# A four-layer graph network: one aggregate moved to the raw matrix, and the last aggregate and its tail taken in parts

**Profiler page.** How to read it: one execution, slowest core, us unless ns; L and a number is a source line. 1 busy time by engine, 2 the same in 40 slices (tenths; PEclk the granted TensorE clock), 3 DMA queues, 4 the chain that set the end, 5 groups by cost and what they waited for, 6 DMA issues and landing times.

```text
span 729.1 us, 9904 instructions
## 1 busy us (share of the span) xinstructions
PE 708.1 (97%) x4196; PEld 548.5 (75%) x4196; DVE 313.6 (43%) x532; ACT 278.6 (38%) x460; POOL 107.5 (15%) x113
## 2 busy tenths in 40 slices
PE   6889999999999999999999999999999999999996
PEld 1358888888557888888766788888855788888885
DVE  5674222522777221441567532232276743134213
ACT  5543322523455421441455432243255543125212
POOL 0351001000325100100035400100023520010000
PEclk9998999999999999999999999999999999999999
DMA  9850000000536000000153400000034000000000
GB/s 347 295 202 16 0 1 1 1 1 0 206 103 242 1 1 1 1 0 1 62 200 131 160 1 1 0 1 1 1 116 145 17 0 1 1 1 1 1 0 30
DMA packets 10108, 41.70 MB, mean 57 GB/s; under 512 B 2384, under 2 KB 2512, under 8 KB 5968
## 3 DMA queue, kind: packets, MB, share of 16 engines
q1 hardware_dynamic: 10064, 41.06, 15.7%
HBM read 38.96 MB, written 2.10 MB: 56 GB/s over the span
## 4 chain that ended last, share of the span: by engine, by line
PE 87%; DVE 6%; DMA 3%; ACT 2%; POOL 1%; issue 1%; SPq 0%; DVEq 0%
PE agg L891 67%; PE agg L861 6%; PE agg L783 4%; PE den L783 4%; DVE a_lo L577 3%; DMA raw<-adj_t 3%; PE den L770 3%; PE den L757 2%; POOL ln_d L362 1%; PE den L796 1%; DVE ln_q L648 1%; PE agg L808 1%; ACT work L468 1%; DVE work L642 0%; DVE xn L672 0%
## 5 line engine op out<-in xcount | busy, mean ns | idle before, releaser
L891 PE MATMUL agg<-a_hi,stat 128*128 128x512 f32 x1152 | 362.1, 394 | 0.8 <-DVE stat L583 0.8
L891 PEld LDWEIGHTS agg<-a_hi,stat 128*128 128x128 f32 x1152 | 212.8, 188 | 53.5 <-issue 8.1
L891 PE MATMUL agg<-a_lo,stat 128*128 128x512 f32 x640 | 240.3, 390 | 1.0 <-DVE a_lo L577 1.0
L891 PEld LDWEIGHTS agg<-a_lo,stat 128*128 128x128 f32 x640 | 120.1, 188 | 29.4 <-issue 3.2
L453 ACT ACTIVATE work<-agg 128x512 f32<-128x512 f32 x80 | 46.8, 596 | 181.6 <-PE agg L891 181.6
L891 PE MATMUL agg<-a_hi,xstat 128*128 128x512 f32 x256 | 102.0, 398 | 3.1 <-DVE xstat L583 3.1
L891 PE MATMUL agg<-a_lo,xstat 128*128 128x512 f32 x256 | 102.0, 398 | 0.0
L577 DVE TENSOR_TENSOR a_lo<-raw,a_hi 128x2048 fp32r<-128x2048 f32 x32 | 79.7, 2510 | 24.8 <-ACT a_hi L423 24.6
L600 DVE TENSOR_TENSOR work<-den,bias 128x512 f32<-128x512 f32 x32 | 22.2, 693 | 142.1 <-PE den L783 142.1
L511 ACT ACTIVATE stat<-work 128x512 fp32r<-128x512 f32 x64 | 40.5, 633 | 87.9 <-DVE work L600 87.9
L861 PE MATMUL agg<-raw,x_in 128*64 128x512 f32 x256 | 60.8, 617 | 9.6 <-DMA raw<-adj_t 9.6
(11 more groups left out here) (63 smaller groups left out, 552.6 us busy)
## 6 DMA issues: line engine op xcount, KB each, us to landing
raw<-adj_t SPq DMA_DIRECT2D x32, 1024.0 KB, 5.8
x_in<-x SPq DMA_DIRECT2D x8, 256.0 KB, 6.0
node_in<-x_feat SPq DMA_DIRECT2D x16, 128.0 KB, 6.1
out<-spare SPq DMA_DIRECT2D x8, 256.0 KB, 2.0
w_whole<-whole SPq DMA_DIRECT2D x1, 352.0 KB, 10.1
bias<-biases SPq DMA_DIRECT2D x1, 352.0 KB, 10.4
work<-weights SPq DMA_DIRECT2D x1, 320.0 KB, 11.2
mk<-mask SPq DMA_DIRECT2D x8, 4.0 KB, 7.2
```

What stands on the lines that cost most here:

```text
L891: ins = nc.tensor.matmul(agg[s][:, cols(h)], stationary[:, c, at], src[s][:, c, cols(h)], start=(c == 0 and i == 0), stop=(c == CH - 1 and ...
```

**Old kernel.**

| what | value |
|---|---|
| median of 3 runs | 730.47 us (729.5 to 731.51) |
| profiled execution, its own time | 730.89 us |
| its span in the trace | 729.1 us |
| PE busy | 708.1 us (97%) |
| DVE, ACT, POOL busy | 313.6, 278.6, 107.5 us |
| chain that ended last, by engine | PE 87%, DVE 6%, DMA 3%, ACT 2%, POOL 1%, issue 1% |
| its largest lines | PE agg L891 67%, PE agg L861 6%, PE agg L783 4%, PE den L783 4%, DVE a_lo L577 3%, PE den L770 3% |

**Reference program.**

```python
def L0(h):                      # k = 0
    node_in = concat([h, adj @ h])
    return tanh(node_in @ W1 + b1) @ W2 + b2
def L1(h):                      # k = 1
    return adj @ (h @ weight) + bias
def L2(h):                      # k = 2, 3, 4
    h = h @ W_embed
    for i in range(3):
        h = relu(adj @ (h @ Wl[i] + bl[i]))
    return (h @ W_proj + b_proj) * mask
def L3(h):                      # k = 5, 6, 7: the same form with W0, W1, W2, Wout
    ...
for L in (L0, L1, L2, L3):
    x = layernorm(x + L(x))     # over the 64 features
```

**Patch.** Aggregate (1, 1) takes its features unsplit from `xn` and the matrix from `raw`, as aggregate 0 does; its dense layer is the paired one, and its biased residual is written to `x_in[1]`. DVE makes `a_lo` of the second batch one slot at a time between the norms (0, 1), (1, 0) and (1, 1). The dense layers of (1, 0), (1, 1) and k = 4 stand at other places. In the last pair, aggregate (7, 1) is taken in three parts of 4, 2 and 2 chunks of nodes, each with its own dense layer, norm and store. The first part has each product as two matmuls of 64 rows, into two banks of PSUM; ACT copies one sum, DVE adds the other, and ACT applies the relu.

```diff
-DENSE_AT |= {(0, 0): (4, 6), (0, 1): (5, 12), (7, 1): (6, 6), (1, 0): (5, 16), (1, 1): (5, 16)}
+DENSE_AT |= {(0, 0): (4, 6), (0, 1): (5, 12), (7, 1): (6, 6), (1, 0): (4, 4), (1, 1): (6, 6), (4, 0): (8, 8), (4, 1): (8, 8)}
...
+ON_RAW = ((0, 0), (0, 1), (1, 1))
...
+PARTS = [(0, HC), (HC, HC + 2), (HC + 2, CH)]
...
+        def last_agg(p):
+            return (agg[1][:, 0:HALF], agg[1][:, HALF:HALF + 2 * P], agg[0][:, 0:2 * P])[p]
+        def last_den(p):
+            return (den[1][:, 0:HC * D], den[1][:, HALF:HALF + 2 * D], den[0][:, 0:2 * D])[p]
...
+            return x_in[s] if (k, s) == (1, 1) else xn[s]
...
+            def store_parts(u):
+                for p, (c0, c1) in enumerate(PARTS):
+                    sp.wait_ge(ln_scaled[1], n_node(7, 0, u) + p)
+                    sp.dma_start(out[batch(1, u), :, c0:c1, :], spare[:, c0:c1, :]).then_inc(out_stored, 16)
...
+                if (k, s) in ON_RAW:
+                    act.wait_ge(agg_done[s], n_agg(k, 1, u))
+                    nc.scalar.activation(work[s][:, 0:HALF], agg[s][:, 0:HALF], ACT.Copy).then_inc(work_ready[s], 2)
+                    return
...
+            def last_refill(u, p):
+                c0, c1 = PARTS[p]
+                if p == 0:
+                    act.wait_ge(agg_done[1], n_agg(7, 0, u) + 1)
+                    nc.scalar.activation(work[1][:, 0:HALF], last_agg(0), ACT.Copy).then_inc(row_copied, 1)
+                    act.wait_ge(rows_summed, 1)
+                else:
+                    act.wait_ge(agg_done[1], n_agg(7, 0, u) + p + 1)
+                nc.scalar.activation(work[1][:, c0 * P:c1 * P], work[1][:, c0 * P:c1 * P] if p == 0 else last_agg(p),
+                                     ACT.Relu).then_inc(work_ready[1], 1)
...
-                    for s in range(2):
-                        finish(7, s, u)
-                        norm(7, s, u)
+                    finish(7, 0, u)
+                    norm(7, 0, u)
+                    act.wait_ge(ln_scaled[0], n_node(7, 1, u))
+                    last_refill(u, 0)
+                    last_refill(u, 1)
+                    last_norm(u, 0)
+                    last_norm(u, 1)
+                    last_refill(u, 2)
+                    last_norm(u, 2)
...
-                if k < 7:
+                if k < 7 and (k + 1, s) not in ON_RAW:
...
-                if not begins(u):
-                    split_adj(1, u, range(1, 2))
                 norm(0, 1, u)
-                split_adj(1, u, range(1 if begins(u) else 2, SLOTS))
-                for k, s in ORDER[2:-2]:
+                split_adj(1, u, range(1, 2))
+                norm(1, 0, u)
+                split_adj(1, u, range(2, 3))
+                norm(1, 1, u)
+                split_adj(1, u, range(3, SLOTS))
+                for k, s in ORDER[4:-2]:
...
+            def last_norm(u, p):
+                c0, c1 = PARTS[p]
+                dve.wait_ge(mask_loaded[1], (u + 1) * 16)
+                dve.wait_ge(xb_ready[1], n_residual(7, u))
+                dve.wait_ge(node_done[1], n_dense(7, 0, u) + 2 * p)
+                for i, c in enumerate(range(c0, c1)):
+                    ins = nc.vector.scalar_tensor_tensor(out=last_y(p)[:, i, :], in0=last_den(p)[:, i * D:(i + 1) * D],
+                                                         scalar=mk[1][:, c:c + 1], in1=xn[1][:, c, :], op0=ALU.mult, op1=ALU.add)
+                ins.then_inc(y_done[1], 1)
+                dve.wait_ge(ln_squared[1], n_node(7, 0, u) + p)
+                nc.vector.tensor_reduce(ln_q[1][:, c0:c1], last_sq(p), AX_X, ALU.add).then_inc(ln_sqsum[1], 1)
+                dve.wait_ge(ln_std[1], n_std(7, 0, u) + p)
+                nc.vector.reciprocal(ln_d[1][:, c0:c1], ln_d[1][:, c0:c1]).then_inc(ln_rstd[1], 1)
+                if p == 0:
+                    dve.wait_ge(out_stored, batch(0, u) * 16 + 16)
+                dve.wait_ge(ln_rstd[1], n_node(7, 0, u) + p)
+                nc.vector.tensor_tensor(spare[:, c0:c1, :], last_y(p), ln_d[1][:, c0:c1].unsqueeze(2).to_broadcast([P, c1 - c0, D]),
+                                        ALU.mult).then_inc(ln_scaled[1], 1)
 
...
-                    for s in range(2):
-                        norm(7, s, u)
+                    norm(7, 0, u)
+                    dve.wait_ge(row_copied, 1)
+                    nc.vector.tensor_tensor(work[1][:, 0:HALF], den[1][:, HALF:N], work[1][:, 0:HALF], ALU.add).then_inc(rows_summed, 1)
+                    dve.wait_ge(ln_scaled[0], n_node(7, 1, u))
+                    for p in range(len(PARTS)):
+                        last_norm(u, p)
...
+                if k == 1 and (k, s) in ON_RAW:
+                    pe.wait_ge(work_ready[s], n_work(k, 1, u))
+                    for half in paired_layer(den[s], s, NODE_W[k]):
+                        half.then_inc(node_done[s], 1)
...
+            def aggregate_xn(s, u, start, stop):
+                for n in list(range(CH * 2))[start:stop]:
+                    c, h = divmod(n, 2)
+                    if c % HC == 0 and h == 0:
+                        pe.wait_ge(ln_scaled[s], n_node(0, c // HC, u))
+                    ins = nc.tensor.matmul(agg[s][rows(h), 0:HALF], xn[s][:, c, :], raw[:, c, cols(h)],
+                                           start=(c == 0), stop=(c == CH - 1))
...
-                if (k, s) == (1, 1):
-                    steps = [(c, i, h) for i in range(len(terms)) for c in range(CH) for h in range(2)]
-                else:
-                    steps = [(c, i, h) for h in range(2) for c in range(CH) for i in range(len(terms))]
+                steps = [(c, i, h) for h in range(2) for c in range(CH) for i in range(len(terms))]
                 for n, (c, i, h) in list(enumerate(steps))[start:stop]:
                     if i == 0 and h == 0 and c % HC == 0:
 
-                        pe.wait_ge(stat_ready[s], n_stat(k, c // HC, u))
-                    if k == 1 and c % 2 == 0 and h == 0:
-
-                        pe.wait_ge((a_hi_ready if i == 0 else a_lo_ready)[c // 2], batch(s, u) + 1)
+                        pe.wait_ge(stat_ready[s], n_stat(k, s, c // HC, u))
+                    if k == 1 + s and c % 2 == 0 and i == 0 and h == 0:
+                        pe.wait_ge(a_lo_ready[c // 2], batch(s, u) + 1)
...
+            def last_aggregate(u, p, start, stop):
+                c0, c1 = PARTS[p]
+                terms = [(a_hi, slice(0, P)), (a_hi, slice(P, 2 * P)), (a_lo, slice(0, P))]
+                steps = [(c, i) for c in range(CH) for i in range(len(terms))]
+                for c, i in steps[start:stop]:
+                    if p == 0 and c % HC == 0 and i == 0:
+                        pe.wait_ge(stat_ready[1], n_stat(7, 1, c // HC, u))
+                    src, at = terms[i]
+                    if p == 0:
+                        for half in range(2):
+                            ins = nc.tensor.matmul((agg[1][:, 0:HALF], den[1][:, HALF:N])[half], stat[1][rows(half), c, at],
+                                                   src[1][rows(half), c, c0 * P:c1 * P],
+                                                   start=(c == 0 and i == 0), stop=(c == CH - 1 and i == len(terms) - 1))
+                            if c == CH - 1 and i == len(terms) - 1:
+                                ins.then_inc(agg_done[1], 1)
+                        continue
...
-                    stage(7, 1, u, 7, 0, u)
-                    first_dense(7, 1, u)
+                    last_aggregate(u, 0, 0, 6)
+                    first_dense(7, 0, u)
+                    last_aggregate(u, 0, 6, None)
+                    last_aggregate(u, 1, 0, 10)
+                    last_dense(u, 0)
+                    last_aggregate(u, 1, 10, None)
+                    last_aggregate(u, 2, 0, 8)
+                    last_dense(u, 1)
+                    last_aggregate(u, 2, 8, None)
+                    last_dense(u, 2)
```

More of the change, by code:

```diff
@@ L59 @@
 LIFT_OF = {2: 0, 5: 1}
-DENSE_OF = {0: 0, 1: 4, 4: 8, 7: 12}
-N_DENSE = 16
 MSG_OF = {2: 0, 3: 1, 5: 2, 6: 3}
@@ L173, in graph_networks @@
         power_set = sem("power_set")
+        rows_summed = sem("rows_summed")
+        row_copied = sem("row_copied")
         ln_rstd = sems("ln_rstd", 2)
@@ L184, in n_agg, with n_stat @@
             return u * 16 + (2 * k + h + 1)
-        def n_stat(k, h, u):
-            return u * 14 + (2 * (k - 1) + h + 1)
+        def n_stat(k, s, h, u):
+            return u * (14 - 2 * s) + (2 * (k - 1 - s) + h + 1)
         def n_residual(k, u):
@@ L205, in n_dense @@
         def n_dense(k, h, u):
-            return u * N_DENSE + DENSE_OF[k] + 2 * (h + 1)
+            return u * 16 + 4 * LN_OF[k] + 2 * (h + 1)
         def n_work(k, h, u):
@@ L230, in cols, with last_y, last_sq @@
             return slice(h * HALF, (h + 1) * HALF)
+        def last_y(p):
+            c0, c1 = PARTS[p]
+            return work[0][:, c0 * D:c1 * D].rearrange("p (c d) -> p c d", d=D)
+        def last_agg(p):
```

(69 more changed lines are left out.)

**After the run.** Change in run time: -1.6%.

The changed kernel takes 718.3 us (median, 717.7 to 720.16) against 730.15 us for the kernel before on the same chip: a ratio of 0.984, with a 95% interval of 0.9816 to 0.9863. The profiled execution took 718.46 us and has a span of 716.7 us, against 729.1 us before.

A forecast was written before the change was run, and what follows sets the result against it. PE was taken to bound the kernel, busy 97% of the span. From 730.5 us, less 4.1 for waits, 2.5 for the clock and 2.8 for PE's work, plus 0.9 for the tail: 722.0 us, range 718.5 to 727.5.

The forecast's parts named there:

- PE's own work: Raw aggregate (1, 1), 6.9 us against 7.3, and its paired dense layer, 0.75 against 1.08: 0.7 us a pair, 2.8 gained in all.
- The waits: PE's waits at (1, 1) and (2, 0) for norms and DVE's second-batch splits: nearly all 4.1 us to go.
- The clock in the first pair: After the wait, slow matmuls of (2, 0) through the dense layer and matmuls behind it: 2.5 us gained without the clock's drop.
- The row tiles: First part of the last aggregate: 64-row pairs should run side by side, so the first half keeps its 5.4 us.
- the way to a slower kernel that was feared most: Row tiles run one after another, 5.4 us more; with a clock drop and a first-pair wait, 737.5 us; chance of slower 0.04.
- The tail: After the last aggregate: small parts shorten it, but copy, add, relu and ACT's norm order cost more; 0.9 us lost.
- The time expected for it: For DVE's order alone changed in the kernel before: about 740 us, from PE's waits for the last slots of `a_lo`.

**Why the prediction fell short.**

The direction and the main mechanisms were right; one term of the sum, PE's own work, was mis-sized, and the time came out 3.7 us lower than forecast, at 718.3 us.

**Main cause of the gain.** Aggregate (1, 1) no longer reads `a_lo`, so DVE can run norm (1, 0) ahead of the last two splits, and PE goes from (1, 1) to (2, 0) without a wait and, in the first pair, without a fall of its clock; besides, PE's own work there is shorter. Of the 13.85 us gained up to the last aggregates, 4.9 are waits, 2.8 the clock and 6.15 the rest. With the raw aggregate kept and DVE's old order put back, PE waited 5.2 us for the features and the kernel took 725.25 us, 7 us more than the change. With DVE's order alone changed in the kernel before, so that (1, 1) still read `a_lo`, PE waited 14.9 us for it and the kernel took 747.74 us against 730.75. Neither half makes the gain of 12 us; the order needs the raw aggregate.

**The waits, forecast at 4.1 us.** Right: the waits for the features of (2, 0), 3.1 us, and for `a_lo`, 1.0 us, are gone. A third, 0.2 us in each pair for the features of (1, 1), is gone too and was left out: 0.8 us.

**The clock in the first pair, forecast at 2.5 us.** Right, slightly small. After a wait of 2.1 us five matmuls had taken 2.50 us before (at the 0.227 us of a long run they take 1.13, not the 1.07 that the forecast set against it). The stretch from the first matmul of (2, 0) to the lift, the dense layer that follows its aggregate, took 13.49 us in the first pair and 10.69 in the second, so the clock had cost 2.8 us. After the change both take 10.14.

**PE's own work, forecast at 0.7 us a pair.** This is the step that failed: it measured about 1.5 us a pair, 6.15 in all instead of 2.8 (the 13.85 us less 4.9 for waits and 2.8 for the clock). In the second pair the gain is 1.99 us, of which 0.33 and 0.2 were waits; 1.46 remain. The kernel before, second pair, the last matmul of (1, 0), then (1, 1) with the narrow dense layer of (1, 0) in it, then the first matmul of (2, 0): start us, us, instruction.

```profile
221.17 0.39 PE L891 MATMUL agg<-a_lo,stat 128*128 128x512 f32 x1
221.75 1.43 PE L891 MATMUL agg<-a_hi,stat 128*128 128x512 f32 x5 [0.20 <-DVE stat L583]
223.11 1.15 PE L770 MATMUL den<-w_whole,work 128*64 128x64 f32 x32
224.19 2.81 PE L891 MATMUL agg<-a_hi,stat 128*128 128x512 f32 x11
226.84 3.79 PE L891 MATMUL agg<-a_lo,stat 128*128 128x512 f32 x16
230.95 0.50 PE L891 MATMUL agg<-a_hi,xstat 128*128 128x512 f32 x1 [0.33 <-DVE xstat L583]
```

I had priced the old aggregate (1, 1) at 32 x 0.227 = 7.3 us, the pace of a long unbroken run. From its first matmul to that of (2, 0) it took 9.20 us; without the wait of 0.33 and the dense layer of 1.08 that is 7.8 us. The five matmuls ahead of the dense layer take 1.36 us instead of 1.13, and the eleven behind it 2.65 instead of 2.50. The raw aggregate takes 1.87 + 5.15 = 7.0. The dense layer that stands inside it, of (1, 0), I had not counted at all: 32 records took 1.08 us among matmuls over the whole array and take 0.93 among the raw ones, which use tiles of 64 columns as it does. And the paired dense layer of (1, 1) I had taken at the 0.75 us of a piece that ended on its last result; where PE goes on to the next matmul it takes 0.62, against the 1.08 of the narrow one before.

Part of the 6.15 us is still the waits' doing. The last matmul of (1, 0) above is shown for 0.39 us, where in an unbroken run the next one starts after 0.23; from its start to the next one's it is 0.58 us, so this wait of 0.20 us cost 0.35. At some 0.15 us for each of the nine waits that are gone, about 1.4 us go to the waits, and some 4.7 us are left to shorter work, still well above 2.8.

The Trainium skill, in "TensorEngine Tiling (Array Packing)", Key Properties, says that a change of the tiling mode, not of the tile alone, drains TensorE. The trace agrees so far: the same dense layer is 0.15 us shorter where the matmuls around it have its own mode. No run here changed the mode alone, or the places of the dense layers alone, so that the mode is the cause is not shown.

**The row tiles.** That the pairs of 64 rows would run side by side was right: the two matmuls of a pair start 0.01 us apart and a pair follows each 0.23 us, the pace of one whole matmul. So nothing is gained by them, and the way to a slower kernel that was feared most, the rows one after another, did not come about.

**The tail, forecast at 0.9 us lost.** Right: 1.0 us. From the seventh matmul of aggregate (7, 0) to the end of the span it was 28.8 us before and 29.8 after; with the old tail put back into the changed kernel it took 28.9 us, with the parts but no row tiles 28.5. Two reasons had been given, and one was right: the second sum does stall PE, by 0.78 us ahead of the first dense layer. The other, that the norms of the first parts hold ACT up ahead of the last relu, was not: this relu began 0.1 us after the last matmul was done.

**The sum.** 730.5 less 4.9 for waits, 2.8 for the clock and 6.15 for PE's work, plus 1.0 for the tail and 0.45 for a later start on the matrix in the profiled execution (28.91 us after 28.47), is 718.1 us, beside 718.3 measured.

**What to carry to other kernels.**

When an operand is taken off a step, look at which order of work that frees on the engine that made the operand: here the order gave 7 us on top of the step, and cost 17 us without it. Price a short aggregate, and a wait, by its own stretch in the trace, from its first matmul to the next one's, and not by the pace of a long run; small layers put among it can cost less or more with the tiles of their neighbours. Splitting a product over rows into two sums brought nothing here, where the whole array was in use before, and the sum of the two then had to be made somewhere on the way to the end.

**What the hardware showed that was not expected.**

With DVE's order alone changed in the kernel before, in the second pair, four matmuls after a wait of 1.60 us still ran in 1.21 us, and four after a second wait of 2.08 us, 3.3 us later, took 2.07 us; single matmuls then followed each 0.43 us, against 0.23, until the dense layer at 238.55 us. That is the lower of TensorE's two levels, 1.2 against 2.4 GHz. The time expected for it had no cost for a fall in the later pairs, where the kernel before showed none (1.00 from 222 to 242 us).

A narrow dense layer of 32 records takes 0.93 us between raw aggregates and 1.08 us between split ones, in the kernel before as in the kernel after.
